# A graph-network kernel: node normalisation from statistics instructions and centred weights in the middle stage, additions on TensorE in the last

### What does this kernel compute?

```python
def _layernorm(x, axis=-1, eps=1e-05):
    m = jnp.mean(x, axis=axis, keepdims=True)
    v = jnp.var(x, axis=axis, keepdims=True)
    return (x - m) / jnp.sqrt(v + eps)

# layer 0: softmax-weighted sum over the edges of a node
m = node_feats[src] + edge_feats
a = ...                                    # softmax of m over the edges with the same dst
agg = jax.ops.segment_sum(m * a, dst, num_segments=N)
out = jax.nn.relu(agg @ W.T + b) + node_feats
# layer 1: graph convolution with symmetric normalisation
deg = jax.ops.segment_sum(ew, dst, num_segments=N)
dinv = jnp.where(deg > 0, jax.lax.rsqrt(jnp.maximum(deg, 1e-12)), 0.0)
h = x @ W.T
msg = h[src] * (dinv[src] * ew * dinv[dst])[:, None]
out = jax.ops.segment_sum(msg, dst, num_segments=N) + bias
return jnp.where(out > 0, out, prelu_w * out)
# together
x = _layernorm(x + layer0(x, edge_attr_64, src, dst, W0, b0))
x = _layernorm(x + layer1(x, src, dst, edge_weight, W1, bias, prelu_w))
```

### What does the change do?

In the middle stage DVE writes z = max(sum, 0) + x into a tile of its own, with the first weights and bias halved at the start so that z is half the sum wanted and one addition is enough (the added constant under the root becomes a quarter). Mean and variance come from the statistics instructions of DVE, the inverse root from ACT by logarithm and exponential, also for `dinv`. PE transposes z itself, neither centred nor scaled, and the second weights are centred once, so that their product is that of centred rows; the inverse deviation goes into the scale that ACT applies to the product. POOL makes `x1` from z by a subtraction and a multiplication for each batch, and one small multiplication for the scale. In the last stage PE adds bias and residual into PSUM by multiplying with the identity (float32) and with a row of ones (bias in three bfloat16 parts); POOL forms slope part plus x1; DVE takes statistics from PSUM and normalises a whole batch with two instructions instead of eight. The lags and the order of the operations change with this, and so do the rings of the stored tiles.

```diff
+    same_half = (p[:, None] // D == p[None, :] // D) / D
+    kept = np.concatenate([ident, shift, ident - same_half], 1)
...
-            staged(sp, (8, store_x1, 4), (11, store_h, 2), (0, load_x, 4))
+            staged(sp, (0, load_x, 4), (8, store_x1, 2), (10, store_h, 2))
...
-            def add_x(b, u, i):
-                pool.wait_ge(S["z1"], b + 1)
-                nc.gpsimd.tensor_tensor(nodes(b), nodes(b), xin[u].rearrange("p (n f) -> p n f", f=D), ALU.add).then_inc(S["z"], 1)
-            def x1_mul(b, u, i):
-                pool.wait_ge(S["z_rstd"], b + 1)
+            pool.wait_ge(S["dinv_sqrt"], 1)
+            nc.gpsimd.tensor_tensor(dinv[:, :], dinv[:, :], rdin, ALU.mult).then_inc(S["dinv_ready"], 1)
+            pool.wait_ge(S["dinv_ready"], 1)
+            def node_scale(b, u, i):
+                pool.wait_ge(S["z_inv"], b + 1)
                 if not first(b, 4):
-                    pool.wait_ge(s_x1st[u], 16 * i)
-                    pool.wait_ge(S["x1_t"], b - 3)
-                nc.gpsimd.tensor_tensor(x1s[u].rearrange("p (n f) -> p n f", f=D), nodes(b), by_node(rstd, b), ALU.mult).then_inc(S["x1m"], 1)
-            staged(pool, (0, add_x, 4), (6, x1_mul, 4))
+                    pool.wait_ge(S["hs_out"], b - 3)
+                held(pool)
+                nc.gpsimd.tensor_tensor(hdv[u], inv[u], at(dinv[:, :], 8 * b, 8), ALU.mult).then_inc(S["z_hd"], 1)
+            def make_x1(b, u, i):
+                if not first(b):
+                    pool.wait_ge(s_x1st[u % 2], 16 * (2 * i + u // 2))
+                z = x1s[u].rearrange("p (n f) -> p n f", f=D)
+                y = sq[u % 2].rearrange("p (n f) -> p n f", f=D)
+                nc.gpsimd.tensor_tensor(y, z, mv[u][:, :, 0].unsqueeze(2).broadcast_to([P, BATCH, D]), ALU.subtract).then_inc(S["zc"], 1)
+                pool.wait_ge(S["zc"], b + 1)
+                nc.gpsimd.tensor_tensor(y, y, inv[u].unsqueeze(2).broadcast_to([P, BATCH, D]), ALU.mult).then_inc(S["x1m"], 1)
+            staged(pool, (2, node_scale, 4), (2, make_x1, 4))
...
-            def add_bias(b, u, i):
-                pool.wait_ge(S["o_sc"], b + 1)
-                nc.gpsimd.tensor_tensor(nodes(b), nodes(b), b1r[:, :].unsqueeze(1).broadcast_to([P, 8, D]), ALU.add).then_inc(S["o_b"], 1)
-            def add_x1(b, u, i):
-                pool.wait_ge(S["o_y"], b + 1)
+            def with_x1(b, u, i):
+                pool.wait_ge(S["o_neg"], b + 1)
+                pool.wait_ge(s_x1in[u], 16 * (i + 1))
+                if not first(b):
+                    pool.wait_ge(S["o_z"], b - 1)
                 held(pool)
-                nc.gpsimd.tensor_tensor(nodes(b), nodes(b), xdt[u].rearrange("p (n f) -> p n f", f=D), ALU.add).then_inc(S["o_z"], 1)
-            staged(pool, (4, add_x1, 2), (1, add_bias, 2))
+                nc.gpsimd.tensor_scalar(xdt[u % 2], xds[u % 2], omslo, None, ALU.mult).then_inc(S["o_t"], 1)
+                pool.wait_ge(S["o_t"], b + 1)
+                nc.gpsimd.tensor_tensor(xdt[u % 2], xdt[u % 2], xin[u], ALU.add).then_inc(S["o_y"], 1)
+            staged(pool, (2, with_x1, 4))
...
+            def inverse_z(b, u, i):
+                act.wait_ge(S["z_mv"], b + 1)
+                if not first(b, 4):
+                    act.wait_ge(S["x1m"], b - 3)
+                nc.scalar.activation(lnv[u % 2], mv[u][:, :, 1], ACT.Ln, bias=epsq).then_inc(S["z_ln"], 1)
+                act.wait_ge(S["z_ln"], b + 1)
+                nc.scalar.activation(inv[u], lnv[u % 2], ACT.Exp, scale=-0.5).then_inc(S["z_inv"], 1)
...
             def scale_h(b, u, i):
                 act.wait_ge(S["hsp"], b + 1)
+                act.wait_ge(S["z_hd"], b + 1)
                 if not first(b):
-                    act.wait_ge(s_hsst[u], 16 * i)
+                    act.wait_ge(s_hsst[u % 2], 16 * (2 * i + u // 2))
                     act.wait_ge(S["hs_acc"], b - 1)
-                held(act)
                 for n in range(BATCH):
-                    last = nc.scalar.activation(hst[u][:, n * D:(n + 1) * D], h_p[u][:, n * D:(n + 1) * D], ACT.Copy,
-                                                scale=at(dinv[:, :], BATCH * b + n))
+                    last = nc.scalar.activation(hst[u % 2][:, n * D:(n + 1) * D], h_p[u % 2][:, n * D:(n + 1) * D], ACT.Copy,
+                                                scale=hdv[u][:, n:n + 1])
                 last.then_inc(S["hs_out"], 1)
-            staged(act, (2, square("z_cen", "z_sum2", "z_sq"), 2), (8, evac2, 2), (4, deviation("z_var", "z_std"), 2), (9, scale_h, 2))
+            staged(act, (2, inverse_z, 4), (3, scale_h, 4), (1, evac2, 2))
...
+                act.wait_ge(S["o_v"], b + 1)
                 if not first(b):
                     act.wait_ge(S["o_y"], b - 1)
-                held(act)
-                nc.scalar.activation(xds[u].rearrange("p (n f) -> p n f", f=D), accn[:, bass.ds(8 * b, 8), 0:D], ACT.Relu, scale=-1.0).then_inc(S["o_neg"], 1)
+                nc.scalar.activation(xds[u % 2], v_p[u][:, :], ACT.Relu, scale=-1.0).then_inc(S["o_neg"], 1)
...
+            dve.wait_ge(S["weights_d"], 16 * 7)
+            V.tensor_scalar(w0[:, :], w0[:, :], 0.5, None, ALU.mult)
+            V.tensor_scalar(b0r[:, 0:D], b0r[:, 0:D], 0.5, None, ALU.mult)
...
+            dve.wait_ge(S["w1_c"], 1)
+            V.tensor_copy(w1[:, :], bank[4][:, 0:P]).then_inc(S["w1_ready"], 1)
...
-                V.scalar_tensor_tensor(nodes(b), nodes(b), 0.0, xin[u].rearrange("p (n f) -> p n f", f=D), ALU.max, ALU.add).then_inc(S["z1"], 1)
-            def centre(ready, summed, done):
-                def f(b, u, i):
-                    dve.wait_ge(S[ready], b + 1)
-                    V.reduce_sum(at(mean, 8 * b, 8), nodes(b), AX_X).then_inc(S[summed], 1)
-                    dve.wait_ge(S[summed], b + 1)
-                    V.scalar_tensor_tensor(nodes(b), by_node(mean, b), -1.0 / D, nodes(b), ALU.mult, ALU.add).then_inc(S[done], 1)
-                return f
-            def variance(ready, summed, done):
-                def f(b, u, i):
-                    dve.wait_ge(S[ready], b + 1)
-                    V.reduce_sum(at(var, 8 * b, 8), sq[u].rearrange("p (n f) -> p n f", f=D), AX_X).then_inc(S[summed], 1)
-                    dve.wait_ge(S[summed], b + 1)
-                    V.tensor_scalar(at(var, 8 * b, 8), at(var, 8 * b, 8), 1.0 / D, EPS, ALU.mult, ALU.add).then_inc(S[done], 1)
-                return f
-            def inverse(ready, done):
-                def f(b, u, i):
-                    dve.wait_ge(S[ready], b + 1)
-                    V.reciprocal(at(rstd, 8 * b, 8), at(rstd, 8 * b, 8)).then_inc(S[done], 1)
-                return f
+                if not first(b, 4):
+                    dve.wait_ge(S["x1_t"], b - 3)
+                    dve.wait_ge(S["zc"], b - 3)
+                held(dve)
+                V.scalar_tensor_tensor(x1s[u].rearrange("p (n f) -> p n f", f=D), nodes(b), 0.0,
+                                       xin[u].rearrange("p (n f) -> p n f", f=D), ALU.max, ALU.add).then_inc(S["z"], 1)
+            def node_statistics(b, u, i):
+                dve.wait_ge(S["z"], b + 1)
+                if not first(b, 4):
+                    dve.wait_ge(S["x1m"], b - 3)
+                held(dve)
+                for n in range(BATCH):
+                    last = V.bn_stats(stats[u % 2][:, n, :], x1s[u][:, n * D:(n + 1) * D])
+                last.then_inc(S["z_st"], 1)
+                dve.wait_ge(S["z_st"], b + 1)
+                held(dve)
+                for n in range(BATCH):
+                    last = V.bn_aggr(mv[u][:, n, :], stats[u % 2][:, n, :])
+                last.then_inc(S["z_mv"], 1)
             def keep_h(b, u, i):
                 dve.wait_ge(S["hs_out"], b + 1)
-                dve.wait_ge(S["x1m"], b + 1)
                 V.tensor_copy(nodes(b), hst[u].rearrange("p (n f) -> p n f", f=D)).then_inc(S["hs_acc"], 1)
-            staged(dve, (0, relu_x, 4), (3, variance("z_sq", "z_sum2", "z_var"), 2), (1, centre("z", "z_sum", "z_cen"), 2),
-                   (5, inverse("z_std", "z_rstd"), 2), (10, keep_h, 2))
+            staged(dve, (1, node_statistics, 4), (0, relu_x, 4), (6, keep_h, 2))
...
-            def with_x1(b, u, i):
-                dve.wait_ge(S["o_neg"], b + 1)
-                dve.wait_ge(s_x1in[u], 16 * (i + 1))
-                if not first(b):
-                    dve.wait_ge(S["o_z"], b - 1)
-                V.scalar_tensor_tensor(xdt[u % 2], xds[u % 2], omslo, xin[u], ALU.mult, ALU.add).then_inc(S["o_y"], 1)
             def statistics(b, u, i):
                 dve.wait_ge(S["o_z"], b + 1)
-                if not first(b):
-                    dve.wait_ge(S["o_out"], b - 1)
+                held(dve)
                 for n in range(BATCH):
-                    last = V.bn_stats(stats[u][:, n, :], at(accn, BATCH * b + n)[:, :, 0:D].rearrange("p n f -> p (n f)"))
+                    last = V.bn_stats(stats[u % 2][:, n, :], v_p[u][:, n * D:(n + 1) * D])
```

(111 more changed lines are left out.)

### What did one profiled run look like?

One profiled execution on the slowest core, in us unless ns is written; L12 is line 12 of the kernel. 1 busy time (PEld: TensorE's weight loads), 2 busy tenths in 40 slices (PEclk: granted clock), 3 DMA queues, 4 the chain that ended last, 5 costly groups with the idle time before them and its releaser, 6 DMA issues.

```text
span 1835.3 us, 57953 instructions
## 1 busy us (share of the span) xinstructions
PE 982.5 (54%) x16034; PEld 861.0 (47%) x16034; DVE 1393.5 (76%) x3746; ACT 907.0 (49%) x2770; POOL 1196.0 (65%) x1193
## 2 busy tenths in 40 slices
PE   0546777877777789376751455544444499300000
PEld 0335666766666778265541444444444488300000
DVE  2458999989889899899951454545554599699999
ACT  0277666666666433277772333333333323566663
POOL 0777777777777078555547777777777557744442
PEclk9978888888888999656675666666666699755555
DMA  2135555555455434266643444444444443233332
GB/s 59 37 66 116 123 129 122 126 119 124 117 119 121 107 94 103 85 198 204 201 167 73 103 101 110 100 109 101 109 101 108 100 111 103 79 103 112 105 112 81
DMA packets 278228, 204.61 MB, mean 111 GB/s; under 512 B 94470, under 2 KB 246461, under 8 KB 278142
## 3 DMA queue, kind: packets, MB, share of 16 engines
q1 hardware_dynamic: 238078, 167.44, 32.2%
q0 software_dynamic: 25088, 25.74, 8.3%
q10 hardware_dynamic: 14976, 10.39, 2.2%
HBM read 125.32 MB, written 77.73 MB: 111 GB/s over the span
## 4 chain that ended last, share of the span: by engine, by line
POOL 34%; DVE 22%; issue 21%; ACT 5%; PE 5%; DMA 4%; DVEq 3%; SPq 3%; POOLq 2%; ACTq 0%
POOL work L552 20%; POOL work L511 7%; POOL acc L302 6%; DVE work L1105 4%; DVE work L1090 3%; DMA work<-in_x 2%; DVE work L962 2%; PE bank L1161 2%; DVE work L1095 2%; DVEq L297 1%; DVE onehot L906 1%; DVE acc L1026 1%; ACT acc L640 1%; POOL work L540 1%; DVE work L963 1%
## 5 line engine op out<-in xcount | busy, mean ns | idle before, releaser
L1161 PE MATMUL bank<-steprow,onehot 128*128 128x65 bf16 (+1 forms) x14208 | 585.4, 207 | 315.7 <-DVE onehot L906 287.8
L1161 PEld LDWEIGHTS bank<-steprow,onehot 128*128 128x128 bf16 x14208 | 556.2, 107 | 344.8 <-DVE acc L302 190.6
L511 POOL DMA_INDIRECT work<-in_x,idx_now x392 | 425.0, 1084 | 166.4 <-issue 113.8
L552 POOL DMA_INDIRECT work<-hs_dram,idx_now x392 | 380.4, 970 | 132.8 <-issue 119.1
L906 DVE TENSOR_SCALAR onehot<-node_of,rel 128x512 bf16<-128x512 bf16 x768 | 254.6, 373 | 0.2 <-issue 0.2
L734 ACT ACTIVATE work<-work,ewe 128x64 f32<-128x64 f32 x392 | 98.9, 335 | 308.2 <-DMA work<-hs_dram,idx_now 308.2
L302 POOL TENSOR_TENSOR acc<-acc,work 128x260 f32 (+1 forms) x208 | 168.6, 810 | 118.5 <-ACT work L667 62.0
L934 DVE TENSOR_TENSOR work<-work 128x520 f32<-128x520 f32 x98 | 67.7, 691 | 233.5 <-ACT work L604 233.4
L302 DVE TENSOR_TENSOR acc<-acc,bank 128x260 f32 (+1 forms) x384 | 160.9, 419 | 60.2 <-issue 50.6
L927 DVE TENSOR_SCALAR onehot<-node_of,rel 128x512 bf16<-128x512 bf16 x416 | 200.7, 559 | 1.6 <-PE bank L1161 1.2
L667 ACT ACTIVATE work<-bank 128x260 f32<-128x260 f32 (+1 forms) x208 | 78.3, 385 | 157.2 <-PE bank L1161 126.0
(11 more groups left out here) (183 smaller groups left out, 1792.3 us busy)
## 6 DMA issues: line engine op xcount, KB each, us to landing
steprow<-rows_dram SPq DMA_DIRECT2D x488, 97.5 KB
rows_dram<-work SPq DMA_DIRECT2D x98, 390.0 KB, 3.8
x_dram<-work SPq DMA_DIRECT2D x49, 256.0 KB, 2.0
hs_dram<-work SPq DMA_DIRECT2D x49, 256.0 KB, 2.2
work<-x_dram SPq DMA_DIRECT2D x49, 256.0 KB, 2.7
work<-in_ef SPq DMA_DIRECT2D x97, 128.0 KB
work<-in_x SPq DMA_DIRECT2D x48, 256.0 KB, 2.8
out<-work SPq DMA_DIRECT2D x48, 256.0 KB, 2.2
```

Of the source, the lines that this page charges most:

```text
L511: nc.gpsimd.indirect_dma_start(g1[u][:, o:o + D], None, x[:, :], bass.IndirectOffsetOnAxis(ap=idx_now[u][:, n:n + 1], axis=0)).then_inc(s_ ...
L552: nc.gpsimd.indirect_dma_start(g3[u][:, n * D:(n + 1) * D], None, hs_d[:, :], bass.IndirectOffsetOnAxis(ap=idx_now[u][:, n:n + 1], axis=0) ...
L1161: last = T.matmul(u[:, q, 0:cols], onehot[:, n, t, q * P:(q + 1) * P], steprow[:, 4 * v + n, t, part, 0:cols], start=(t == 0 and part == 0 ...
```

### What were the times without the change?

| what | value |
|---|---|
| median of three runs | 1834.6 us (1834.33 to 1837.57) |
| profiled execution, its own time | 1837.09 us |
| profiled execution, span of the trace | 1835.3 us |
| mean granted TensorE clock | 0.741 of full speed |
| busy DVE / POOL / PE / ACT | 1393.5 / 1196.0 / 982.5 / 907.0 us |
| instructions | 57,953 |

### What was expected?

It took DVE, with waits, to bound the last stage and a two-turn loop of waits the middle one: 1834.6 - 50 (last stage) + 3 (colliding stores) = 1788 us. No range for the total, only a slower case of about 1890 us.

### Did it help?

The edit cost 9.0% of the run time.

The changed kernel takes 2001.2 us (1999.61 to 2002.58, four runs) beside 1835.1 us of the kernel before in the same runs: a ratio of 1.090 (95% interval 1.088 to 1.092), 166 us slower. The profiled execution spans 1999.9 us.

A forecast was written before the change was run, and what follows sets the result against it.

The forecast's parts named there:

- DVE sets the pace before, and the change frees it: Both stages: DVE, busy 191.8 of 212 and 225.9 of 250 us, falls to some 2.8 and about 3.4 us a batch.
- A turn of the last stage takes 3.8 to 4.1 us, since the engines' shares overlap: Last stage: DVE's about 3.4 us plus waits gives 3.8 to 4.1 us a batch, saving 50 us in 49 batches.
- The price of PE's work: Last stage: two float32 products of 512 columns a batch on PE, 2.7 us at a clock of 0.64.
- A cycle of two turns in the middle stage: Middle stage: ACT's scaling waits for the product's store to land; 8.2 us for two turns, 4.1 us a turn.
- The way through POOL and DVE: Middle stage loop: two POOL passes of 1.06 us, a subtraction freeing DVE's ring and a multiplication releasing the x1 store.
- The issue: Middle stage loop: the SP queue issues the product's store behind the store of x1, 0.33 us of issue.
- The landing: Middle stage loop: the product's store takes 2.2 us to land, and ACT's scaling waits for it.
- The way to a slower kernel: Middle loop at 5.5 us a turn, PE at clock 0.50 keeping the last stage at 5 us: about 1890 us total.

### Why was the prediction wrong?

The forecast was 1788 us, 47 us faster than before; measured were 2001.2 us, 166 us slower. The main cause is a cycle of waits in each of the two rebuilt stages, that is, a round of operations on several engines in which each waits for the one before and the first for the last. The last stage grew by 116.5 us and the middle stage by 49.5 us. With the last stage's cycle opened, by swapping two operations of DVE, the kernel took 135 us less; with the middle stage's opened, by giving one store a lag of 8 turns instead of 10, 89 us less; with both, 1777.1 us.

That this last time lies near the forecast of 1788 us is in part luck. The forecast had the last stage at 200 us (50 less than before) and the middle stage at 215 (3 more); with both cycles opened they took 226.5 and 175.2 us, and the two errors nearly cancel.

**DVE sets the pace before, and the change frees it: right.** DVE's busy time fell from 226 (of 250 us) to 164 us in the last stage and from 192 (of 212 us) to 163 us in the middle stage. That was worth nothing as long as DVE waited.

**A turn of the last stage takes 3.8 to 4.1 us, since the engines' shares overlap: wrong, and this is the step that failed.** I added up each engine's work and took the largest, DVE's 3.4 us, with some waits. The turn took 7.5 us, because PE and DVE took turns instead of overlapping:

- PE's list puts the residual product of batch b-3 ahead of the value product of batch b; the value product also waits until batch b-4 has left its bank, that is, for the first normalising pass of b-4.
- DVE's list puts the statistics of b-3 ahead of the normalising of b-4, and the statistics of b-3 wait for the residual product of b-3, which PE has only just done.

So each turn runs residual product, statistics, first normalising pass, value product, bias product, next residual product in a row: 2.08 + 1.15 + 0.64 + 0.66 + 2.07 + 0.60 us are 7.2 us, and handoffs make it 7.5 us. Four banks of PSUM for the values look like four turns of slack; the order within a turn left none. With the normalising put ahead of the statistics a turn fell to 4.5 us with the products as long as before, and the kernel took 1866.1 us, 135 us less. Even so the forecast turn was too short: the stage then took 227.5 us for 49 batches, 4.6 us each, and the chain that ended last went from DVE's statistics over ACT's inverse root back to DVE's first normalising pass, a path that the forecast did not add up.

**The price of PE's work: mis-sized, but not the cause.** I took 2.7 us a batch from the middle stage and left out the bias product; with the clock granted at its lower level (0.50, 1.2 GHz) the three products take 4.6 us, from 1803.14 to 1807.76 us in the turn measured. The stage's granted clock was 0.57 while PE idled in each turn, and 0.76 with the order swapped, when it idled less. In the cycle the full 4.6 us counted; once it was open PE was busy in 163 of 227.5 us.

**A cycle of two turns in the middle stage: right in its mechanism, mis-sized.** I foresaw that ACT's scaling would wait for the landing of a store that the SP queue issues only behind a load and the store of x1, and gave it 8.2 us for two turns, 4.1 us each and no loss. It took 10.3 us. Three terms were too small:

- The way through POOL and DVE. I priced two POOL passes of 1.06 us. The longer branch is one POOL pass of 1.05 us and then DVE's node operation, which takes 1.44 us there and 0.66 us by itself.
- The issue. I took one issue of 0.33 us. From the end of the node operation to the issue of the product's store it took 1.47 us (946.38 - 944.91), since a load and the store of x1 stand ahead of it.
- The landing. I took 2.2 us from the stage before the change; issued right behind a load and the store of x1 it took 2.9 us in this round, 3.0 us in the median.

With that store's lag cut from 10 turns to 8 it stands behind a load that waits for the node operation of a batch two earlier. By the lists the same round then has four turns instead of two, by estimate 10.3 / 4 = 2.6 us each, less than DVE's own work of 155 / 49 = 3.2 us a batch. The middle stage took 176.4 us, not 261.5, and the kernel 1912.4 us.

The stage shows the cycle closing in its own first turns, in DVE's timeline after the change. The node operation comes about every 2.7 us up to 764.00 us. The first product store is issued at 769.41 us; ACT's scaling, idle for 10.74 us, goes on at 772.75 us when it has landed, and DVE's next node operation, which hangs on this by ACT's root and POOL's subtraction, comes at 777.08 us, 6.55 us after the one at 770.53 us.

```profile
758.61 0.78 DVE L1045 SCALAR_TENSOR_TENSOR work<-acc,work 128x512 f32<-128x512 f32 x1
...
761.35 0.66 DVE L1045 SCALAR_TENSOR_TENSOR work<-acc,work 128x512 f32<-128x512 f32 x1
...
764.00 0.66 DVE L1045 SCALAR_TENSOR_TENSOR work<-acc,work 128x512 f32<-128x512 f32 x1
...
767.05 1.42 DVE L1045 SCALAR_TENSOR_TENSOR work<-acc,work 128x512 f32<-128x512 f32 x1 [0.32 <-POOL work L557]
...
770.53 0.84 DVE L1045 SCALAR_TENSOR_TENSOR work<-acc,work 128x512 f32<-128x512 f32 x1
...
777.08 1.42 DVE L1045 SCALAR_TENSOR_TENSOR work<-acc,work 128x512 f32<-128x512 f32 x1 [3.56 <-POOL work L557]
```

ACT's timeline of the same turns:

```profile
772.75 1.74 ACT L731 ACTIVATE work<-bank,work 128x64 f32<-128x64 f32 x8 [10.74 <-DMA hs_dram<-work]
```

**The way to a slower kernel.** I named the middle cycle at 5.5 us a turn, close to the 5.2 us measured, together with a last stage held at 5 us by PE's low clock, 1890 us in all. For the last stage that was the wrong mechanism: not PE's work but the order of the lists, and so a turn took 7.5 us and not 5.

### What carries over to other kernels?

Where engines run a software pipeline by fixed lists, follow each wait back through the lists until it returns to the same operation, count the turns that the ring gives on the way round, and divide the time of the round by them; no turn can be shorter than the largest quotient, whatever the busy shares say. A deep ring gives no slack where the order of a list takes it away: here DVE freed a bank only after an operation that waited for PE, and PE's next product waited for that bank. When every engine of a stage is well under full and the timeline shows two of them alternating, try the order within a turn or a lag before touching any operation: here two such edits, without a changed instruction of work, turned 9% slower into 3% faster.

### What did the runs show of the hardware?

DVE's node operation, which reads two float32 tiles in SBUF, takes 0.66 us alone and 1.42 us when a POOL pass over SBUF has started just ahead of it; POOL's own pass stays at 1.04 us. The timeline of the middle stage after:

```profile
776.90 1.04 POOL L559 TENSOR_TENSOR work<-work 128x512 f32<-128x512 f32 x1
...
777.08 1.42 DVE L1045 SCALAR_TENSOR_TENSOR work<-acc,work 128x512 f32<-128x512 f32 x1 [3.56 <-POOL work L557]
```

The 0.66 us are those of 761.35 us above, when POOL was idle. DVE's operation begins 0.18 us after POOL's and ends 0.56 us after POOL's end, about as if it had run only from there. The Trainium skill (SBUF — State Buffer, "Who interferes with whom") says that a VectorE instruction with two SBUF inputs contends with a GpSimd instruction that reads SBUF, that the port pair they share is an exclusive lock, and that the order of issue decides which of the two blocks; the trace agrees, with 1.42 instead of 0.66 us for DVE, which came second. By the same section a VectorE instruction with at most one input in SBUF, outside the modes that use both ports, does not contend. The first normalising pass of the last stage agrees: it reads its values from PSUM and took 0.66 us from 1809.76 us beside POOL's addition (1809.60 us, 1.26 us long), and 0.69 us with POOL idle in the run with the normalising put first (1749.59 us).

POOL's multiplication by one value for each partition took 1.56 us for 512 columns, longer than its addition of two tiles of that size, 1.26 us in the last stage, and than its two-input passes of the middle stage, 1.04 and 1.05 us in the median. It was not always DVE that lost time: in the run with the normalising put first, DVE's second normalising pass, with two inputs in SBUF, started 0.06 us after such a multiplication (1754.48 and 1754.42 us) and took 0.69 us, while the multiplication took 2.10 us. The trace does not show why.
